# Another column order for the staged K of a grouped-head attention

### What is the reference?

```python
# x: (16, 2048, 1024); H = 16 heads, hd = 64
Q = (x @ Wq.T).reshape(b, s, h, hd)
K = (x @ Wk.T).reshape(b, s, h, hd)
V = (x @ Wv.T).reshape(b, s, h, hd)
scores = einsum('bshd,bstd->bsht', Q, K) / sqrt(hd)
attn = softmax(scores, axis=-1)
out = einsum('bsht,bstd->bshd', attn, V).reshape(b, s, dm)
x = layernorm(x + out @ Wfc.T)
# then three cycles of a coupling network (1024-1024-512-256-1, gelu),
# a twist of the four quarters of x, and a second layernorm
x = layernorm(x + ffn(x))
```

### Which lines change?

`Ks` is written so that the 32 tokens of a unit stand in their natural order, group after group; the copy out of PSUM reads each group with a step of 4 f32 values. A score matmul then reads its moving operand from `KX` as 16 heads with 8 neighbouring tokens each, 32 elements apart, in place of 128 elements with a step of 4. The mask rows of `KX` follow the new order. Q, its mask rows, the DMAs and their sizes stay, and each score keeps its place in PSUM.

```diff
@@ scores
                 mm = te.matmul(S[u % 2][:, g * 128:(g + 1) * 128],
                                bass.AP(QX, o, [[8192, 72], [4, 128]]),
-                               bass.AP(KX, o, [[8192, 72], [4, 128]]),
+                               bass.AP(KX, uu * 512 + g * 8, [[8192, 72], [32, 16], [1, 8]]),
                                start=True, stop=True)
@@ evict
             elif kind == "K":
-                a.activation(bass.AP(Ks, c * 32, [[4096, 128], [256, 16], [1, 32]]),
-                             src.rearrange("p (u t) -> p u t", u=16), AF.Copy).then_inc(sEV, 1)
+                a.activation(bass.AP(Ks, c * 32, [[4096, 128], [256, 16], [8, 4], [1, 8]]),
+                             src.rearrange("p (u i g) -> p u g i", u=16, g=4), AF.Copy).then_inc(sEV, 1)
@@ kernel
-        "mw": np.where(same, 0.0, NEG).astype(np.float32),
+        "mw": np.where(np.arange(8)[:, None] == (np.arange(8192) % 8)[None, :], 0.0, NEG).astype(np.float32),
```

### What does the profiler show before the change?

How to read it: one execution, slowest core, us unless ns; L and a number is a source line. 1 busy time by engine, 2 the same in 40 slices (tenths; PEclk the granted TensorE clock), 3 DMA queues, 4 the chain that set the end, 5 groups by cost and what they waited for, 6 DMA issues and landing times.

```text
span 1262.7 us, 22264 instructions; the slowest of 8 cores (1252.2 to 1262.7 us)
## 1 busy us (share of the span) xinstructions
PE 1063.8 (84%) x5914; PEld 529.7 (42%) x5914; DVE 683.9 (54%) x1216; ACT 766.2 (61%) x2065; POOL 161.9 (13%) x381
## 2 busy tenths in 40 slices
PE   0367998989989899999995869999999999999740
PEld 0123554545545555455553434444443434344210
DVE  0000565656656566566663664755748393846662
ACT  0122776666766766667663665758776777768642
POOL 1000000000000000000010000041505041231411
PEclk9778999999999999999997989999999999999875
DMA  9966547665577563664799112031423234131325
GB/s 155 167 106 91 96 122 170 132 133 96 134 174 122 127 144 112 166 134 119 161 179 198 51 67 60 1 85 29 140 68 101 78 90 133 36 101 34 107 70 175
DMA packets 190488, 140.93 MB, mean 112 GB/s; under 512 B 134664, under 2 KB 163592, under 8 KB 188432
## 3 DMA queue, kind: packets, MB, share of 16 engines
q1 hardware_dynamic: 187424, 117.58, 37.6%
q0 software_dynamic: 2944, 21.92, 11.0%
HBM read 94.24 MB, written 50.38 MB: 115 GB/s over the span
## 4 chain that ended last, share of the span: by engine, by line
PE 54%; DVE 12%; DMA 12%; issue 11%; ACT 8%; SPq 1%; DVEq 1%; ACTq 0%; POOLq 0%; POOL 0%
PE D L318 35%; DMA v_scr<-Vs 6%; PE S L340 4%; PE S L237 3%; DVE tmp L785 3%; DMA KX<-Ks 3%; PE T L340 2%; PE AV L340 2%; DMA wv<-wv 2%; PE AV L265 2%; ACT Pe L471 2%; DVE Z L802 2%; PE T L250 1%; PE X L356 1%; ACT h L540 1%
## 5 line engine op out<-in xcount | busy, mean ns | idle before, releaser
L471 ACT ACTIVATE Pe<-S,nm 128x128 bf16<-128x128 f32 x512 | 181.3, 369 | 140.5 <-DVE nm L713 140.2
L318 PE MATMUL D<-xT,w 128*128 128x512 bf16 x768 | 186.1, 382 | 0.7
L318 PE MATMUL D<-wv,xT 128*128 128x512 bf16 x512 | 124.5, 391 | 52.1 <-DMA wv<-wv 29.3
L713 DVE TENSOR_REDUCE nm<-S 128x4 f32<-128x512 f32 x128 | 88.0, 687 | 128.2 <-PE S L237 126.5
L732 DVE CAST attT<-AV 64x256 bf16<-64x256 f32 x128 | 53.5, 418 | 175.5 <-ACT attT L513 174.4
L318 PE MATMUL D<-wfc,attT 128*128 128x512 bf16 x512 | 129.4, 399 | 19.1 <-DVE attT L732 19.1
L340 PE MATMUL S<-h,w 128*128 128x512 bf16 x384 | 116.3, 385 | 25.7 <-ACT h L540 25.4
L318 PE MATMUL D<-xT,wq 128*128 128x512 bf16 x512 | 122.0, 384 | 8.4 <-ACT Vs L483 8.4
L318 PE MATMUL D<-xT,wk 128*128 128x512 bf16 x512 | 119.7, 379 | 0.0
L318 PEld LDWEIGHTS D<-xT,w 128*128 128x128 bf16 x768 | 74.6, 98 | 91.0 <-issue 4.7
L506 ACT ACTIVATE PT<-T 128x512 bf16<-128x512 bf16 x128 | 76.5, 598 | 59.3 <-PE T L250 58.8
(11 more groups left out here) (127 smaller groups left out, 1766.0 us busy)
## 6 DMA issues: line engine op xcount, KB each, us to landing
xr<-xr SPq DMA_DIRECT2D x32, 512.0 KB, 5.5
s_scr<-s SPq DMA_DIRECT2D x32, 512.0 KB, 3.8
sL<-s_scr SPq DMA_DIRECT2D x32, 512.0 KB, 4.8
out<-oT SPq DMA_DIRECT2D x32, 384.0 KB, 4.8
xT<-xT POOLq DMA_DIRECT2D x8, 1024.0 KB, 11.2
v_scr<-Vs SPq DMA_DIRECT2D x128, 64.0 KB
V<-v_scr SPq DMA_DIRECT2D x128, 64.0 KB
QX<-Qs SPq DMA_DIRECT2D x32, 256.0 KB, 4.8
```

Source lines behind the costliest of these rows:

```text
L318: mm = te.matmul(out, l, r, start=(k == 0), stop=(k == 7))
L471: ins = a.activation(Pe[u % 2][:, g * 128:(g + 1) * 128], S[u % 2][:, g * 128:(g + 1) * 128], AF.Exp, bias=nm[:, j:j + 1], scale=1.0, accu ...
L713: v.tensor_reduce(nm[:, j:j + 4], S[u % 2][:, :].rearrange("p (g t) -> p g t", g=4), AX.X, ALU.max, negate=True).then_inc(sNM, 1)
```

### What were the times without the change?

| what | value |
|---|---|
| time, median of 3 runs | 1263.79 us (1260.49 to 1265.71) |
| the profiled execution: its own time | 1264.3 us |
| its span, slowest core (7) | 1262.7 us |
| spans of the 8 cores | 1252.2 to 1262.7 us |
| TensorE matmul busy | 1063.8 us (84%) |
| ScalarE busy | 766.2 us (61%) |
| VectorE busy | 683.9 us (54%) |
| score matmuls in the trace | 119.9 to 745 us, 512 of them |

### What did the forecast say?

The prediction took TensorE to bound the attention: 32 us saved, perhaps 25 after the strided weight load, 20 after waits for ScalarE, with 1 us at most charged for the K copy; forecast 1244 us, range 1229 to 1264 us.

### Did it help?

The edit saved 0.65% of the run time.

| | before | after |
|---|---|---|
| median of 20 runs each | 1263.58 us (1255.93 to 1270.46) | 1255.53 us (1247.71 to 1325.85) |
| ratio after / before | | 0.9935, 95% interval 0.991 to 0.996 |

The change makes the kernel faster by 0.65%, some 8 us (5 to 11 by the interval).

A forecast was written before the change was run, and what follows sets the result against it.

The forecast's parts named there:

- The price of the moving operand's step of 4 elements: Attention score matmuls: the stride halves their pace against transposes; packed runs save 0.25 us per unit, 32 us over 128 units.
- The path named for no gain: Score matmuls: the strided weight load holds them at 0.12 us; nothing saved, K copy costs a few us, 1266 us.
- The deduction for a pace between the two: Score matmuls: QX weights keep the step of 4 and load longer than the transposes', leaving perhaps 25 of 32 us.
- The K copy, charged with 1 us at most: ScalarE's 64 copies of K out of PSUM: reading with a step might lengthen them, 1 us at most.
- TensorE set the pace: Attention: TensorE, busy 189.94 of 200 us, is the limit, so its shorter slots mostly come off the end.
- about a fifth: Attention slots: this share of the saving goes to TensorE waiting for ScalarE, leaving 20 of 25 us.

### Why was the prediction half right?

The kernel became faster, as forecast, at a time inside the range; but the forecast gain was 20 us and the measured one is 8 us. The range, 1229 to 1264 us, reached from a gain of 35 us to none, so that the time lies in it says little.

**What held.** The price of the moving operand's step of 4 elements held. The prediction took the score matmuls to run at half the transposes' pace because of the moving operand, worth 0.25 us for each unit: the four of a unit went from 0.48 to 0.23 us, and the matmul time of the scores fell by 31 us, from 81.2 to 50.1 us. The path named for no gain, that the strided weight load would keep the old pace, did not come about: a load still takes 113 ns (115 before), and four score matmuls take 0.23 us all the same. The deduction for a pace between the two, 32 us down to 25, was therefore wrong; it made the forecast better by luck, for without it the gain would have been set still further above the measured one. The K copy, charged with 1 us at most, takes 603 ns (604 before).

**The step that failed.** The prediction read from TensorE's busy time, 189.94 of 200 us, that TensorE set the pace, and put the part that would be lost to waiting for ScalarE at "about a fifth". About four fifths were lost: TensorE's work fell by 1.0 us per four slots and the time of four slots, the period, from 18.73 to 18.52 us. (A slot is TensorE's work between the scores of one unit of 32 tokens and those of the next: four score matmuls, transposes, a weighted sum and two dense steps; every fourth slot's dense steps are the output projection.) TensorE did not set the pace even before: its own work takes 17.95 us of the 18.73, as the kernel before showed when VectorE's and ScalarE's work was cut short.

**The main cause** is a loop of dependences through ScalarE, VectorE and TensorE that closes every four slots and takes 18.5 us. It goes through TensorE for about 4.6 us, and only one of the four score groups of a period lies on that part: the one in the slot of the output projection. With the change's packed runs of 8 given to those units alone, one in four, the period was 18.52 us, the same as with the whole change; with the packed runs given to the other three in four it was 18.73 us, the same as before. So only about a quarter of the 31 us could count, and the 0.21 us per period is one score group's 0.25 us, less a few hundredths that the output projection then waits for VectorE. Some 5.5 of the 8 us come off in the slots between the boundaries of the blocks, about 2 of them in the first block, before the loop has closed; the other 2 to 3 lie mostly at the boundaries, where the cores differ by more than that, and how they come about stays open.

**That the rest is held by the loop,** and not by a limit inside TensorE, is shown by shortening it. With VectorE's statistics 0.79 us shorter, the changed kernel's period fell by just that, to 17.72 us, still above the 16.97 us of TensorE's own work (four slots of 4.13 us and 0.45 us for the transposes of finished rows); the kernel with the step of 4 fell to 17.95 us, where TensorE had no wait left. With ScalarE's copy of the transposed rows cut to an eighth besides, the latter stayed at 17.95 us, while the changed kernel went on to about 17.4 us: the change became worth 0.5 to 0.6 us per period. Even then the full 1.0 us was not reached; by the trace a second loop through ScalarE and VectorE, with no score group in it, takes 17.38 us, but it was not cut in its turn.

**Could it be read before?** In part. The trace of before had the weighted sum waiting for 19.5 us in all, twice in four slots, and its slots took 5.16, 4.82, 4.38 and 4.37 us where the early slots of the first block took 4.37 us. The eight transposes of finished rows, which stand in every fourth slot, explain 0.45 us of that; the rest, some 0.8 us of each period, is time in which TensorE already waited, and it says that the slots had a pace that wasn't TensorE's.

The Trainium skill (Perfetto Trace Analysis, section "Identifying the Most-Contended Engine") advises to find the engine with the highest occupancy and to optimize that one first; TensorE is to be judged there not by the busy share of its matmuls but by its share of the peak and by its weight loads. Here no engine's occupancy told the limit: after the change, of 200 us, ScalarE was busy for 131, VectorE for 127, TensorE's matmuls for 184 and its weight loads for 98, and a loop through all three engines set the pace.

### What carries over to other kernels?

Where engines hand work round in a fixed order, look for the loop: follow one operation to the same operation a period later through what it waits for or stands behind, and add up the times; only what lies on that loop counts. Before pricing a saving on the busiest engine, look at whether its slots have equal work and unequal spacing, or small waits that recur at the same place in each period, for the saving will go into those waits. To prove it cheaply, apply the change to part of the units, those on the loop and then the others, and compare the periods in the trace, which agreed to 0.03 us between cores where whole runs scattered by 10 us.

### What was not expected of the hardware?

A moving operand in bf16 with a step of 4 elements streams here at half the pace of runs of 8: 0.48 against 0.23 us for four matmuls of 128 columns. The stationary operand with the same step (72 partitions) loads in 113 to 115 ns against 97 to 106 ns for the transposes' packed one (128 partitions), and didn't hold back the matmuls. ScalarE reads PSUM with a step of 4 f32 as fast as packed (603 and 604 ns for 128x512).

The Trainium skill (SBUF — State Buffer, section "Door 1: The DMA port swizzle", its note on cachelines) says that two accesses to each 16-byte line are enough for full bandwidth, so that bf16 could be strided without a price up to a step of 8 elements, the line's length. A step of 4 makes two accesses to a line, and by that rule the change would save nothing on TensorE; the measured 0.48 and 0.23 us go against it, for TensorE's moving operand.
